# A graph layer and an attention layer on eight cores: PV in tasks of two key tiles, other ring sizes, ones rows from GpSimd, and new orders for all engines

## What was changed

PV becomes one task for two key tiles, which waits for the four exponentials of both. The probability ring grows from 6 to 8 tiles, the strip ring shrinks from 12 to 8. The ones rows under the keys, written by one DMA before, are written by four GpSimd memsets. The ranks of the scheduler become one number for each kind of task and group; the scheduler also counts a changeover of TensorE between 32-column ("striped") and whole matmuls (0.19 and 0.13 us), and takes a ready task within a reach of 0.07 us (TensorE) or 0.2 us (ScalarE) of the earliest by rank. More VectorE tasks of the tail are planned as users of the port shared with GpSimd. The instructions of all other tasks stay as they are, in new orders.

```diff
-BLOCK_RING, STRIP_RING, PROB_RING = 8, 12, 6
+BLOCK_RING, STRIP_RING, PROB_RING = 8, 8, 8
 RANKS = {
-    "chunk": (-2.15, -0.0), "cmax": (2.25, 0), "scores": (1.08, 0.0), "exp": (-14.27, 0.0), "pv": (16.62, 2.29),
...
+    "warm": (9.0, 9.0, 9.0, 9.0), "key_ones": (26.73, -14.51, -21.58, 18.18), "masks": (1.0, 1.0, 1.0, 1.0),
...
+    "max_rows": (-1.74, -10.52, -40.03, 60.44), "scores": (-2.96, -6.76, -9.83, -17.21),
+    "exp": (-24.01, -3.17, 20.6, 7.3), "pv": (71.56, 18.69, 1.85, -13.83), "add_pair": (-3.08, 18.6, 30.62, -13.68),
...
+REACH = {"PE": 0.07, "ACT": 0.2, "DVE": 0.0, "POOL": 0.0}
...
+def rank_of(name):
+    kind = name[0] + "_x1" if name[0] in ("rstd", "refine") and name[1] >= NG else name[0]
+    return RANKS[kind][group_of(name)]
...
-    add(("key_ones",), "SP", 0.0, [("rest_w",)], rank=0.6)
+    for h in range(NH):
+        add(("key_ones", h), "POOL", 1.9, [("key_ones", h - 1)] if h else [], shared=True)
...
-            add(("col_sum", g, q), "PE", (4 * GW if q > g else 3 * GW, 0.15), after, rank=1)
+            add(("col_sum", g, q), "PE", (4 * GW if q > g else 3 * GW, 0.02), after)
...
-            after += [("pv", t - PROB_RING), ("sums", (t - PROB_RING) // 2) if t % 2 == 0 else ("add_pair", (t - PROB_RING) // 2)]
-        add(("exp", i), "ACT", 0.2 + 0.00166 * n, after, free=("scores", i), rank=1)
-    for t, (g, k) in enumerate(TILES):
-        n = EQ - first_query(g, k)
-        after = [("exp", 2 * t + 1), ("v", g)] + ([("pv", t - 1)] if t else [])
-        add(("pv", t), "PE", (4 * n, 0.14), after, claim="O" if k == 0 else None, rank=3.5 + g)
...
+            after.append(("sums" if t % 2 == 0 else "add_pair", (t - PROB_RING) // 2))
+        add(("exp", i), "ACT", 0.2 + 0.00166 * n, after, free=("scores", i))
+    for p in range(len(TILES) // 2):
+        g, k = TILES[2 * p]
+        wide, more = EQ - first_query(g, k), EQ - first_query(g, k + 1)
+        after = [("exp", 4 * p + 3), ("v", g)] + ([("pv", p - 1)] if p else [])
+        add(("pv", p), "PE", (4 * (wide + more), 0.03), after, claim="O" if k == 0 else None)
+        after = [("exp", 4 * p + 3), ("pv", p)] + ([("add_pair", p - 1)] if p else [])
+        add(("add_pair", p), "POOL", 0.22 + 0.0085 * more, after, shared=True)
+        after = [("add_pair", p), ("pv", p)] + ([("sums", p - 1)] if p else [])
+        add(("sums", p), "PE", (4 * wide, 0.02), after)
...
+STRIPED, TO_STRIPS, TO_WHOLE = ("pv", "sums", "col_sum"), 0.19, 0.13
...
-            if best is None or (start, rank) < best[0]:
-                best = (start, rank), name, bank
+            turn = 0.0
+            if on == "PE" and (name[0] in STRIPED) != striped:
+                turn, rank = TO_WHOLE if striped else TO_STRIPS, rank + RANKS["turn_over"][0]
+            key = (max(start, clock[on] + REACH.get(on, 0.0)), rank, start)
+            if best is None or key < best[0]:
+                best = key, name, bank, max(start, clock[on] + turn)
...
-                elif kind == "key_ones":
-                    sp.wait_ge(const_steps, 6)
-                    sp.dma_start(keys[KR:KR + 4, :, :].bitcast(F32).rearrange("r h (b c) -> r (h b) c", c=P),
-                                 ones[KR:KR + 4, :].unsqueeze(1).to_broadcast([4, NH * NT, P])).then_inc(key_ones_in, 16)
...
+                if kind == "key_ones":
+                    h = name[1]
+                    pool.memset(keys[KR:KR + 4, h, :].bitcast(F32), 1.0).then_inc(s["key_ones"], 1)
+                    pool.wait_ge(s["key_ones"], h + 1)
...
-                        act.wait_ge(s["pv"], nth("pv", old))
...
                 elif kind == "pv":
-                    t = name[1]
-                    g, k = TILES[t]
-                    q0 = first_query(g, k)
+                    p = name[1]
+                    g, k = TILES[2 * p]
                     if k == 0:
                         claim(name)
                     pe.wait_ge(s["v"], nth("v", k // GT))
-                    pe.wait_ge(s["exp"], nth("exp", 2 * t + 1))
-                    for h in range(NH):
...
+                    pe.wait_ge(s["exp"], nth("exp", 4 * p + 3))
+                    for t in (2 * p, 2 * p + 1):
+                        k = TILES[t][1]
+                        q0 = first_query(g, k)
+                        for h in range(NH):
+                            last = pe.matmul(banks["O"][D * h:D * h + D, q0:EQ], v_all[:, k, h, :], prob_view(t)[:, h],
+                                             start=k == 0, stop=k == GT * g + GT - 1, skip_group_check=True)
                     last.then_inc(s["pv"], 1)
```

More of the change, by code:

```diff
@@ L93, in query_group @@
-def query_group(name):
+    "warm": (9.0, 9.0, 9.0, 9.0), "key_ones": (26.73, -14.51, -21.58, 18.18), "masks": (1.0, 1.0, 1.0, 1.0),
+    "stats1": (-20.36, -23.51, 45.66, 25.03), "rstd": (9.44, -18.72, 34.74, -15.11),
+    "refine": (25.47, -19.5, -18.24, 26.26), "xn": (-19.65, 26.82, -3.85, 0.52),
+    "xn_b": (-79.31, -34.99, 19.18, -26.41), "bias": (41.62, -7.57, -23.13, 66.45),
+    "turn": (14.37, 5.51, -0.82, -32.86), "xnT": (-23.01, 5.92, -25.82, -10.76),
+    "zero": (-38.23, -13.27, 35.34, -49.41), "cols": (-1.62, -22.91, -28.97, 16.59),
@@ new lines @@
+    "edge_sum": (29.42, -7.9, 39.1, 36.02), "nbr": (23.62, -1.45, 21.07, 31.83), "base": (18.94, 22.01, 45.51, 13.38),
+    "edge_w": (-11.75, 1.03, 1.37, -10.61), "group": (-55.28, 0.28, 1.85, 45.91), "x1": (28.93, 53.69, 21.25, 11.31),
[3 rows of a table added]
+    "features": (-16.56, -37.0, -11.19, -31.17), "sxT": (8.08, 19.84, -5.58, -1.01),
+    "keys": (-23.69, -24.68, -38.42, -11.83), "queries": (-21.17, -12.32, -3.59, -6.53),
+    "hi_k": (44.24, -33.12, -2.09, 11.13), "lo_k": (-14.46, -19.85, 28.93, -10.8), "hi_q": (19.84, 14.59, 5.91, 4.91),
@@ new lines @@
+    "lo_q": (13.12, -7.25, 12.59, 31.58), "values": (-13.58, -11.48, -41.23, -5.48), "v": (28.42, 38.42, 26.71, 55.29),
+    "own": (-4.27, 2.3, -34.1, -19.17), "own_back": (-25.88, 28.47, 61.93, -28.51), "acc": (-3.14, 1.06, 29.26, 56.93),
+    "edge": (-18.14, -8.07, 24.95, 1.84), "col_sum": (-4.41, -58.73, 56.45, 10.04),
+    "chunk": (-28.03, -9.56, -16.12, -15.53), "cmax": (-9.22, 34.97, 22.49, 19.1),
+    "row_max": (21.08, -1.99, -33.0, 26.6), "turn_max": (5.22, 7.65, -24.18, 3.17),
+    "max_rows": (-1.74, -10.52, -40.03, 60.44), "scores": (-2.96, -6.76, -9.83, -17.21),
@@ new lines @@
+    "exp": (-24.01, -3.17, 20.6, 7.3), "pv": (71.56, 18.69, 1.85, -13.83), "add_pair": (-3.08, 18.6, 30.62, -13.68),
+    "sums": (-10.69, 13.54, 17.8, -18.98), "heads": (21.1, 13.87, -9.0, -2.2), "row_sums": (-22.21, -32.64, 21.84, 7.0),
+    "logits": (-18.7, 34.96, 24.51, -14.23), "mix_turn": (-35.28, 0.03, -8.24, 10.97),
+    "gate_shift": (15.8, -4.31, 6.2, 14.62), "gate_exp": (48.6, -17.53, -41.43, 19.34),
[3 rows of a table added]
+    "fx_turn": (33.1, -0.63, -28.15, 19.48), "fxT": (13.3, 6.08, 13.16, -18.25), "nonzero": (2.1, 41.68, -10.64, 4.32),
@@ new lines @@
+    "fc1": (-18.52, -17.39, -24.86, -6.35), "hidden": (-15.69, 0.15, 1.85, -14.47),
+    "hidden_m": (-2.05, 29.03, -11.16, 22.25), "fc2": (-6.27, 13.01, 26.28, 66.67),
+    "fc_out": (13.97, -11.49, -39.2, -13.73), "back": (-29.44, 37.66, 7.07, -17.84),
[3 rows of a table added]
+    "foutT": (-4.39, 9.89, 8.53, 8.48), "fout": (-21.38, 3.6, 10.17, 25.83),
+    "out_logits": (68.51, 13.61, -18.57, -2.12), "out_shift": (7.69, 1.65, -23.68, 8.78),
+    "out_exp": (-18.81, 14.86, 7.47, 61.24), "result": (18.02, 60.28, -8.14, 56.95),
@@ new lines @@
+    "store": (21.58, -43.27, -31.96, 37.81), "turn_over": (14.39, 7.19, 32.77, -4.77),
+}
+REACH = {"PE": 0.07, "ACT": 0.2, "DVE": 0.0, "POOL": 0.0}
+TAIL = ("own_back", "logits", "mix_turn", "gate_shift", "gate_exp", "shared", "centred1", "square1", "var1", "rstd1", "normed1", "fx_turn", "fxT", "nonzero", "fc1", "hidden", "hidden_m", "fc2", "fc_out", "back", "centred2", "square2", "var2", "rstd2", "normed2", "out_turn", "foutT", "fout", "out_logits", "out_shift", "out_exp", "result", "store")
@@ L98, in query_group @@
         return UNITS[i][0]
[L99 to L108, removed]
+    if kind in ("add_pair", "sums"):
+        return TILES[2 * i][0]
+    if kind == "pv":
+        return TILES[2 * i][0]
+    if kind in TAIL:
+        return HG * i + HG - 1
+    return i % NG
+def rank_of(name):
+    kind = name[0] + "_x1" if name[0] in ("rstd", "refine") and name[1] >= NG else name[0]
+    return RANKS[kind][group_of(name)]
 MB = 3.15
+LOADED = ("x", "gnn_w", "rest_w", "block", "strip")
 def tasks():
@@ L118, in add @@
     def add(name, on, us, after=(), claim=None, free=None, rank=1, shared=False):
-        todo[name] = (on, us, list(after), claim, free, shared, rank_of(name, rank))
+        todo[name] = (on, us, list(after), claim, free, shared, rank if name[0] in LOADED else rank_of(name))
     for i in range(WARM):
-        add(("warm", i), "PE", (GW, 0.0), [("warm", i - 1)] if i else [], rank=9)
+        add(("warm", i), "PE", (GW, 0.0), [("warm", i - 1)] if i else [])
```

(69 more changed lines are left out.)

71 lines of the change are left out of this document (23 added, 48 removed), and 9 rows, old and new, of the table RANKS.

## The computation

```python
# x (2048, 128), adj (2048, 2048)
def gnn(x, adj, weight, bias):                     # called with layernorm(x)
    neighbours = adj @ x
    edges = einsum('ij,ji->i', adj, adj)[:, None]
    return concatenate((x, neighbours, edges), axis=1) @ weight + bias

def ffn(x, ...):                                   # 4 heads, 4 experts, D = 32
    sx = einsum('bsh,ndh->bnsd', x, hl_w) + hl_b
    q = einsum('bnsd,neod->bneso', sx, wq); k = ... ; v = ...
    scores = einsum('bnesd,bntd->bnest', q, k) * d ** 0.5 + causal
    qkv = einsum('bnest,bntd->bnesd', softmax(scores), v)
    # gate softmax over the experts, residual, layernorm, a small MLP in each head, layernorm, output gate
    ...
x = x + gnn(layernorm(x), adj, ...)
return x + ffn(layernorm(x), ...)
```

## Baseline

| | |
|---|---|
| median of 3 runs | 244.96 us (244.94 to 248.7) |
| profiled execution, its own time | 245.74 us |
| its span on the slowest core | 243.9 us (cores: 240.5 to 243.9) |
| TensorE matmul busy | 219.4 us (90%) |
| VectorE busy | 157.4 us (65%) |
| ScalarE busy | 105.3 us (43%) |
| GpSimd busy | 46.2 us (19%) |
| DMA | 28.66 MB, mean 117 GB/s |

### Its profile

How to read it: one execution, slowest core, us unless ns; L and a number is a source line. 1 busy time by engine, 2 the same in 40 slices (tenths; PEclk the granted TensorE clock), 3 DMA queues, 4 the chain that set the end, 5 groups by cost and what they waited for, 6 DMA issues and landing times.

```text
span 243.9 us, 4003 instructions; the slowest of 8 cores (240.5 to 243.9 us)
## 1 busy us (share of the span) xinstructions
PE 219.4 (90%) x1345; PEld 118.7 (49%) x1345; DVE 157.4 (65%) x436; ACT 105.3 (43%) x232; POOL 46.2 (19%) x36
## 2 busy tenths in 40 slices
PE   6679999849999969999999799999999949999882
PEld 2244426314366435576547466556665525456330
DVE  2558763742789359683977979888856661574734
ACT  2313201311934492354923479654523815750121
POOL 2042200000000000000000433454423253761000
PEclk9858999997999997999999999999986967999998
DMA  6999999999999959600000000000000000000000
GB/s 176 258 304 319 331 326 265 273 210 288 340 262 327 314 142 248 226 24 3 0 1 0 19 0 3 1 3 0 0 3 0 3 0 1 3 3 13 0 0 11
DMA packets 12552, 28.66 MB, mean 117 GB/s; under 512 B 1396, under 2 KB 4084, under 8 KB 12532
## 3 DMA queue, kind: packets, MB, share of 16 engines
q1 hardware_dynamic: 12532, 28.40, 39.3%
HBM read 28.01 MB, written 0.26 MB: 116 GB/s over the span
## 4 chain that ended last, share of the span: by engine, by line
PE 58%; DMA 23%; DVE 11%; ACT 3%; issue 3%; SPq 2%; POOLq 0%; DVEq 0%; ACTq 0%
DMA strips<-adj_rows 19%; PE bank_A L1012 14%; PE bank_O L1125 7%; DMA pack<-weights 4%; PE bank_O L1134 4%; PE bank_S L1091 3%; PE bank_S L1112 3%; PE bank_E L1112 2%; PE bank_A L1112 2%; PE bank_A L1091 2%; PE bank_E L1026 2%; DVE newton L629 1%; PE bank_M L998 1%; DVE newton L628 1%; PE bank_M L1112 1%
## 5 line engine op out<-in xcount | busy, mean ns | idle before, releaser
L1012 PE MATMUL bank_A<-blocks,xn 128*128 128x512 f32 x128 | 65.2, 639 | 4.0 <-DMA blocks<-adj_turned 4.0
L607 POOL TENSOR_TENSOR probs<-probs 128x1024 f32<-128x1024 f32 (+2 forms) x20 | 38.5, 1930 | 150.6 <-PE bank_O L1125 132.5
L659 DVE CUSTOM_DVE_ANT_0 strips<-strips,blocks 128x512 f32<-128x512 f32 (+3 forms) x40 | 24.7, 636 | 21.9 <-DMA strips<-adj_rows 18.6
L1012 PEld LDWEIGHTS bank_A<-blocks,xn 128*128 128x128 f32 x128 | 24.1, 202 | 27.8 <-issue 19.5
L708 DVE TENSOR_REDUCE chunk_max<-bank_S 128x1 f32<-128x512 f32 (+1 forms) x35 | 21.6, 624 | 8.7 <-PE bank_S L1091 8.5
L1125 PE MATMUL bank_O<-probs,v_all 128*32 128x256 f32 (+3 forms) x320 | 24.6, 379 | 0.5 <-ACT row_sums L920 0.5
L933 ACT ACTIVATE probs<-bank_S 128x512 f32<-128x512 f32 (+3 forms) x28 | 14.7, 530 | 13.1 <-PE bank_S L1112 10.0
L902 ACT ACTIVATE keys<-bank_S 32x512 fp32r<-32x512 f32 x24 | 14.1, 588 | 12.2 <-PE bank_S L1063 11.9
L1091 PE MATMUL bank_S<-keys,queries 96*128 96x512 f32 (+1 forms) x35 | 16.6, 474 | 0.0
L933 ACT ACTIVATE probs<-bank_E 128x512 f32<-128x512 f32 (+3 forms) x19 | 9.6, 506 | 16.1 <-PE bank_E L1112 16.0
L933 ACT ACTIVATE probs<-bank_A 128x512 f32<-128x512 f32 (+3 forms) x23 | 12.4, 541 | 6.4 <-PE bank_A L1112 4.0
(11 more groups left out here) (223 smaller groups left out, 363.7 us busy)
## 6 DMA issues: line engine op xcount, KB each, us to landing
blocks<-adj_turned SPq DMA_DIRECT2D x32, 512.0 KB, 13.4
strips<-adj_rows SPq DMA_DIRECT2D x28, 256.0 KB, 13.9
x<-x_tokens SPq DMA_DIRECT2D x4, 256.0 KB, 8.4
strips<-adj_rows SPq DMA_DIRECT2D x4, 192.0 KB, 14.1
pack<-weights SPq DMA_DIRECT2D x1, 653.5 KB, 17.3
strips<-adj_rows SPq DMA_DIRECT2D x4, 128.0 KB, 14.4
pack<-weights SPq DMA_DIRECT2D x1, 320.0 KB, 10.0
strips<-adj_rows SPq DMA_DIRECT2D x4, 64.0 KB, 14.1
```

Source lines behind the costliest of these rows:

```text
L607: pool.tensor_tensor(total, total, more, ALU.add).then_inc(s["add_pair"], 1)
L659: dve.tensor_tensor_reduce(out=strip, in0=strip, in1=blocks[:, n % BLOCK_RING, j % BLOCK_TILES, cols], scale=1.0, scalar=0.0, op0=ALU.mult ...
L1012: last = pe.matmul(bank[:], xn[:, first + j, :], blocks[:, n % BLOCK_RING, j, :], start=i == 0 and j == 0, stop=i == BLOCKS - 1 and j == B ...
```

## On the chip

New time over old: 0.940, so faster.

| | before | after |
|---|---|---|
| median | 245.11 us | 230.50 us |
| ratio | | 0.940, 95% interval 0.938 to 0.942 |
| slowest core's span, profiled execution | 243.9 us | 228.7 us |
| TensorE matmul busy | 219.4 us | 208.9 us |
| GpSimd busy | 46.2 us | 52.6 us |

The kernel became 14.6 us faster, about four times the forecast gain of 3.5 us. (A few executions fell in a slower state of the chip, here 248.7 us before and 248.5 us after: ratios and intervals are without them, and so is the median of the run with PV split again, the only one given that they move by more than half a microsecond.) First the page of the kernel after: total busy time, and busy tenths and granted clock in 40 slices.

The account below looks back on a forecast made before the run. TensorE was taken to set the end from about 95 to about 220 us. From 245.0 us: -2.2 (fewer changeovers), -1.0 (planned orders), +0.7 (strip ring), -1.0 (gaps and clock) gave 241.5 us, range 236.5 to 246.5.

Parts of the forecast that it names:

- The bound: From about 95 to about 220 us TensorE sets the end, with lost clock and changeovers in its busy time.
- The orders: The new orders move every idle gap and clock dip; counted as -1 us, with a wide spread.
- The changeover: TensorE's change to 32-column matmuls and back costs about 0.14 us; halved PV tasks save 2.2 us, planned orders 1 us.
- The deeper probability ring pays for it: PV on TensorE now waits for four exponentials, but the deeper probability ring makes up for that; no time counted.
- The smaller strip ring: Strip ring from 12 to 8: waiting strip loads hold back block loads in the same queue; counted as +0.7 us.
- The ones rows: Written on GpSimd, early and off the path; counted as nothing.
- The strongest way to slower: Smaller strip ring starves TensorE while adjacency streams, the clock halves behind gaps: about 250.5 us; slower by over 2%: 0.09.

## Looking back

### Why the prediction was wrong

The forecast was 241.5 us (236.5 to 246.5); the kernel took 230.5 us. The direction was right, though most of the chance was put on a change within 2%; the size was wrong by a factor of four. The main cause of the measured outcome is the new orders of the engines: with PV split again into tasks of one key tile, and all else of the change kept, the kernel took 234.0 us, so some 11 of the 14.6 us need no merge and about 3.5 us are the merge. In the mean of the cores TensorE's idle time fell from 25.8 to 18.5 us in that kernel and the cost of the half clock from 9.3 to 3.4 us, while the rest of its time rose by 1.4 us (with the whole change 19.9 us idle and 2.5 us of clock). A strip ring of 8 in the kernel before gave nothing, and the merge alone, with a probability ring of 6 or 8, made it 24 to 27 us slower. What stays beside the orders in these 11 us is the way the ones rows are written, for an estimated 1.5 us at most, as told below.

**The bound, right as far as the runs show.** TensorE was named as the limit, with gaps and a half clock in its time. It was busy for 90% of the span before and 91% after, and every run that became faster had less idle and less half-clock time on it. (The last of the adjacency landed at about 104 us and not at 95, which changes nothing in the sum.)

**The orders, the step that failed.** The prediction read 6.8 us lost to the clock at 170 to 210 us, 1.8 us at 40 to 60 us and 4.65 us idle there, and then put the new orders down as 1 us for all gaps and clock dips together, since their outcome was not known. These fell by 12.8 us: 6.0 us of idle time and 6.8 us of clock. Three windows of the kernel before show some of them on core 6: a stretch at the half clock, the gap of 3.1 us in TensorE, and what came behind it (busy time by engine as in the other stretches; the granted clock is the third number from the end):

```profile
181.00:188.00 7.00, 7.00 (x51) 4.03 (x50) 4.42 (x13) 1.32 (x5) 1.81 (x1) 0.55 0.00 0
...
195.50:199.00 3.50, 0.41 (x3) 0.23 (x3) 3.22 (x4) 0.00 (x0) 2.78 (x2) 0.80 0.00 0
199.00:204.50 5.50, 5.50 (x33) 2.59 (x33) 0.52 (x2) 2.69 (x6) 0.00 (x0) 0.51 0.00 1
```

TensorE stood idle for a transpose whose input came late, and then ran 5.5 us at 0.51, its lower level of 1.2 GHz. The gap was in all eight cores at this place, with the half clock behind it. The input came late because two VectorE steps that take 0.16 us alone took 2.3 us each. They ran from 193.69 to 196.01 us and from 196.04 to 198.30 us, and GpSimd ran two adds of probability tiles in just that time:

```profile
193.62 4.67 POOL L607 TENSOR_TENSOR probs<-probs 128x1024 f32<-128x1024 f32 x2 [4.45 <-PE bank_O L1125]
```

With GpSimd's adds cut to one column a head, in the kernel before, the steps took 0.16 us, the gap was gone and the kernel took 239.2 us, 5.5 us less (3.9 to 7.1; TensorE also waited less for the adds themselves). The Trainium skill, "SBUF — State Buffer", section "SBUF: two separate sides", says that VectorE and GpSimd share a pair of ports which one instruction holds to its end while the other engine waits in full, and that a VectorE instruction with two inputs in SBUF meets it while GpSimd reads SBUF. The trace agrees: both steps have two inputs, and the second ended within 0.02 us of the second add.

With filler matmuls put into this gap the half clock behind it was gone in seven of eight cores, and these took 1.7 us less from the last accumulation to the last sums. But the gap does not explain all of the clock. In the first of the three windows TensorE was busy for 7.00 of 7 us at 0.55, ahead of the gap, and each core has such a stretch of 3.4 to 6.8 us from about 180 us on. In the mean of the cores it cost 2.3 us and the one behind the gap 2.8 us. After the change four cores still have 3.4 us of the early one. What lowered the clock there is not shown.

In the kernel after, three stretched VectorE steps remain:

```profile
181.56 2.25 DVE L793 TENSOR_TENSOR gate_share<-exp_inv,gate_inv 128x16 f32<-128x16 f32 x1
...
187.39 2.13 DVE L812 TENSOR_SCALAR var<-sum 128x4 f32<-128x4 f32 x1
...
190.71 2.51 DVE L820 TENSOR_TENSOR normed<-centred,rstd 128x128 f32<-128x128 f32 x1
```

They cost TensorE little, since its order has enough other work ahead of what they feed: from 170 to 190 us it is busy 18.98 of 20 us at full clock, and from 190 to 210 us 19.11 of 20. The change marked these tail steps as users of the shared port in the plan, and the prediction passed that part over.

How much is the scheduler and how much are the ranks? With the new scheduler, the merge, the rings and the ones rows by GpSimd, but the old ranks, the kernel took 238.2 us. So 6.6 us of the gain stand without new ranks and 7.7 us hang on them. Most of the first share lies ahead of the end of the accumulations (130.3 us before, 120.8 with the old ranks, 122.0 after; some of this is attention work that moved behind that end, while idle and half-clock time there fell from 18.6 to 12.7 and 13.2 us), the second share behind it (89.1 us with the old ranks to the last sums, 80.5 after). Which of the scheduler's parts (changeover, reach, port, fillers) gave the first share, and how much of it is the merge, was not taken apart.

**The changeover, right in kind, its price too low, its sum close by luck.** The prediction saw 0.57 us for a lone PV task against 0.43 us for one in a row, called that 0.14 us the cost of going to 32 columns and back, and counted 3.2 us in all, some 23 changes. Splitting PV again at the new orders cost about 3.5 us for 16 more changes, 0.22 us each (0.23 by TensorE's work in the traces). The change took away 17 of them (59 to 42), so by this price some 3.7 us (an estimate); the rest of TensorE's time fell by 2.2 us only, with 11 more filler matmuls of 0.21 us in it. Part of the price is paid by the whole matmuls next to PV, as these score tasks of the kernel before show (start, length, engine, line):

```profile
190.65 0.74 PE L1112 MATMUL bank_S<-queries,keys 100*128 100x256 f32 x4
191.23 0.40 PE L1112 MATMUL bank_A<-queries,keys 100*128 100x256 f32 x2
191.47 0.40 PE L1112 MATMUL bank_M<-queries,keys 100*128 100x256 f32 x2
191.70 0.40 PE L1112 MATMUL bank_E<-queries,keys 100*128 100x256 f32 x2
```

In a row each starts 0.24 us behind the last, but the two tasks of the first row, right behind a 32-column task, took 0.58 us together, 0.10 more than 0.48. A score task between two 32-column tasks took 0.43 us (207.54 to 207.97 us), 0.19 more. By the rows 0.14 + 0.19 = 0.33 us is the price of one excursion to 32 columns and back, and only its first part was read. The plan of the changed scheduler, with 0.19 and 0.13 us for the two directions, has about the same. The Trainium skill, "TensorEngine Tiling (Array Packing)", section "Key Properties", says that a change of the tiling mode drains the engine. These rows agree in that both neighbours of a change take longer; they show no drain as such.

**"The deeper probability ring pays for it", aimed at the wrong wait.** The prediction saw that PV now waits for four exponentials, which cost TensorE 0.6 us in the kernel after, but not that GpSimd's add stands between PV and the sums. With the merge alone at the old orders the kernel took 269.6 us: the add of 2.38 us began only behind the merged PV, and TensorE waited for it before the sums again and again. With a ring of 8 tiles it took 271.6 us, so the ring was no help. Only an order with the sums behind the next PV brought it to 247.0 us. The merge needed new orders to be worth anything, and adding its gain to theirs as independent terms was a mistake of form.

**The smaller strip ring, not refuted.** It was counted as 0.7 us more. In the kernel before, a strip ring of 8 gave 245.76 us against 245.08 us, ratio 1.002 (0.999 to 1.006): between nothing and 1.4 us. The load queue's waits for column sums grew from 7.6 to 33.7 us on the slowest core, so the length of such a wait says little of the time. At the new orders it was not tried.

**The ones rows, open.** They were called off the path. On GpSimd they are: four memsets of 1.80 us end by 9.6 us. But the DMA that they replace was issued in the middle of the adjacency, and TensorE then waited for a block (timelines of core 6, before):

```profile
42.00 0.83 SPq L542 DMA_DIRECT2D keys<-ones  x1
...
54.69 3.42 PE L1012 MATMUL bank_A<-blocks,xn 128*128 128x512 f32 x4 [3.54 <-DMA blocks<-adj_turned]
```

From 47 to 63 us the DMA records hold 320 packets of 512 bytes on each core, 256 of them ones rows, and they took 1.4 to 1.7 us of the time of all 16 DMA engines, which had no room to spare there (a DMA share of 1.01 from 40 to 60 us). So up to about 1.5 us, an estimate from these records, of what is put down to the orders may belong to the ones rows; no run tried them apart.

**The strongest way to slower** was a strip ring that starves TensorE while the adjacency streams. It did not come; that part of the kernel became 8.3 us shorter.

### What to carry to other kernels

Where the order of a kernel is planned anew, the idle gaps and half-clock stretches of its limiting engine are the size of what can be won or lost; read them off the traces as a budget (here 25.8 us idle and 9.3 us of clock, of which 19.9 and 2.5 us stayed) and don't put them down as noise. A merge of tasks on one engine also moves the start of whatever another engine does between them: look for that dependence (here an add of 2.4 us between PV and its sums) before counting the saved overhead. And a gap costs more than its length when the clock falls behind it: with the merge alone at the old orders 15.8 us more idle came with 11.5 us more lost to the clock. The clock also fell where TensorE had not been idle, so the loss is to be read from the granted clock and not worked out from the gaps.

### What the runs showed of the hardware

- An excursion from whole-array to 32-column matmuls and back costs in both directions: 0.14 us on the 32-column task and 0.19 us on a whole-array task that stands between two of them, and 0.20 to 0.23 us for each in the run that put 16 of them back.
- Small VectorE steps took 2.1 to 2.5 us while GpSimd added 128x1024 float32 tiles. The two of them that made the gap took 0.16 us each when those adds were cut to one column a head.
- Idle time of TensorE and loss to its clock grew together: with the merge at the old orders the stretch behind the accumulations had 21.7 us idle and 14.2 us lost to the half clock, against 5.5 and 5.1 us before; with short adds 1.7 and 1.7 us. But TensorE also ran at 0.55 from 181 to 188 us in the kernel before, behind 5 us in which it was busy all the time.
